# Decoder layer, self-attention part: row sums of the value codes in place of one of the two offset products, exponent sums in PSUM, the negated maximum taken straight and later, query and key codes read where they lie

## The edit

The value codes of all keys are summed once for each batch: 32 products of 512 columns with a one-column selector (`pick`) put the sums of 16 half rows in PSUM bank 3 (each twice, on partitions 0 to 15 and 32 to 47), ACT copies them as bf16, DVE subtracts on the second set, so that high and low part are both kept. In the attention-value products one product a pair of heads, of `v_sums` with a column of `minus` repeated 256 times, replaces the two with `minus`. The accumulated sums of the exponentials go to PSUM banks 6 and 7, and the dot products use three slots of two banks. The negated maximum is taken from the row maximum itself without rounding it first, and two codes later. The second set of staging copies is gone. At the end of the softmax stage the smallest sum is sent to PE before the last reciprocal and scale. Three integer conversions of late weights go from DVE to ACT, and the filler products (`keep_clock`) are two of 128 columns where there was one of 256.

```diff
             sp.wait_ge(sem("dots_max_unit"), B * DOT_UNITS + 2 * STAGES)
-            for s in range(STAGES):
-                stage_group("codes", s, s)
             sp.wait_ge(sem("xbv_rows"), 1)
             sp.dma_start(bv_dram, xbv_rows).then_inc(sem("xm_saved"), 16)
             sp.wait_ge(sem("xm_saved"), 32)
             for grp in range(B * GROUPS):
-                if grp + STAGES < B * GROUPS:
-                    stage_group("codes", grp + STAGES, grp % STAGES)
                 if grp >= 2:
                     transpose_group(grp - 2)
...
+            link(pl.memset(pick[:], 0.0))
+            pl.memset(pick[:, 15:16], 1.0)
+            pl.memset(pick[:, 47:48], 1.0)
+            link(pl.memset(minus[:], 0.0))
+            link(pl.affine_select(out=minus[:], in_=minus[:], compare_op=ALU.not_equal, fill=-OFFSET,
+                                  base=0, pattern=[[-1, 2 * B]], channel_multiplier=1))
+            pl.affine_select(out=minus[:], in_=minus[:], compare_op=ALU.not_equal, fill=-OFFSET,
+                             base=-32, pattern=[[-1, 2 * B]], channel_multiplier=1).then_inc(sem("ctx_ones"), 1)
...
             def keep_clock(n, bank):
 
-                for _ in range(n):
-                    mm(ps[:, bank, 0:N], ones_bf[:], minus[:])
+                for _ in range(2 * n):
+                    mm(ps[:, bank, 0:P], ones_bf[:], ones_bf[:])
...
-            def dots_unit(u, slot):
-
-                cq, st = u % 2, stage[:, u // 2]
+            def dots_unit(u, slot, st):
+
+                cq = u % 2
...
-            with pe.Fori(0, B) as b:
-                for u in range(DOT_UNITS):
-                    if u % 2 == 0:
-                        pe.wait_ge(sem(f"staged_codes{u // 2}"), b * 16 + 16)
-
-                    pe.wait_ge(sem("y_ready_u"), b * DOT_UNITS + u + 1)
-                    dots_unit(u, u % DOT_RING).then_inc(sem("dots_codes_unit"), 1)
-            pe.wait_ge(sem("exp_done"), B * DOT_UNITS + 2)
-            keep_clock(26, 1)
-            across(0, diag, 1)
-            keep_clock(18, 1)
-            pe.wait_ge(sem("attn_scale"), 1)
-
-
+            for unit in range(B * DOT_UNITS):
+                pe.wait_ge(sem("y_ready_u"), unit + 2)
+                dots_unit(unit, unit % CODE_RING, qk[:, unit // DOT_UNITS, unit // 2 % GROUPS]).then_inc(sem("dots_codes_unit"), 1)
             pe.wait_ge(sem("cast_v"), len(QKV_CODE_DVE))
             pe.wait_ge(sem("cast_a"), CODE_UNITS - len(QKV_CODE_DVE) + 4)
+            pe.wait_ge(sem("ctx_ones"), 2)
+            pe.wait_ge(sem("y_ready_u"), B * DOT_UNITS + 2)
+            for row in range(2 * B):
+                b, half = row // 2, row % 2
+                for mc in range(2):
+                    last = mm(ps[:, 3, :], pick[:, 15 - row:143 - row],
+                              v_codes[:, 2 * b + mc, half * BANK:(half + 1) * BANK],
+                              row == 0 and mc == 0, row == 2 * B - 1 and mc == 1)
+            last.then_inc(sem("sums_ps"), 1)
+            pe.wait_ge(sem("exp_done"), B * DOT_UNITS + 2)
+            keep_clock(24, 2)
+            across(0, diag, 1)
+            keep_clock(20, 2)
+            pe.wait_ge(sem("attn_scale"), 1)
+            pe.wait_ge(sem("v_sums"), 1)
...
                     pair = 2 * g + pj
                     cols = slice(pj * N, (pj + 1) * N)
-                    for mc in range(2):
-                        mm(ps[:, bank, cols], v_codes[:, 2 * b + mc, pair * P:(pair + 1) * P], minus[:],
-                           mc == 0, False)
+                    row = 2 * b + pair // 4
+                    mm(ps[:, bank, cols], v_sums[:, (pair % 4) * P:(pair % 4 + 1) * P],
+                       minus[:, row:row + 1].to_broadcast((P, N)), True, False)
...
+            act.sem_inc(sem("row_inv"), 2)
             with act.Fori(0, B) as b:
                 for u in range(DOT_UNITS):
-                    unit = b * DOT_UNITS + u
+                    unit, bank = b * DOT_UNITS + u, SUM_BANK + (u // 2) % 2
+                    act.wait_ge(sem("neg_max"), unit + 1)
+                    act.wait_ge(sem("fine"), unit + 1)
                     if u % 2 == 0:
-                        act.wait_ge(sem("neg_max"), b * 4 + u // 2 + 1)
-                    act.wait_ge(sem("fine"), unit + 1)
+                        act.wait_ge(sem("row_inv"), b * GROUPS + u // 2 + 1)
                     for pos in range(4):
                         ins = sc.activation(e_ring[:, u % 4, pos], y_ring[:, u % 4, pos], ACT.Exp,
                                             scale=scale_reg, bias=neg_max[:, u % 4, pos:pos + 1],
-                                            accum_out=row_sums[:, bass.ds(unit * 4 + pos, 1)])
+                                            accum_out=ps[:, bank, bass.ds(b * 16 + u // 4 * 8 + u % 2 * 4 + pos, 1)])
                     ins.then_inc(sem("exp_done"), 1)
 
+
+            act.wait_ge(sem("sums_ps"), 2)
+            sc.activation(v_sums, ps[:, 3, :], ACT.Copy).then_inc(sem("sums_kept"), 1)
+
+            def late_integers():
+                act.wait_ge(sem("late_max"), 4)
+                for last in range(B * GROUPS - FINE_RING, B * GROUPS):
+                    act.wait_ge(sem(f"transposed{last % FINE_RING}"), 16 + 16 * (last // FINE_RING))
+                sc.activation(w_out_i.rearrange("p j d -> p (j d)"), w_out_f.rearrange("p j d -> p (j d)"), ACT.Copy,
+                              scale=i4[:, 3:4]).then_inc(sem("w_out_i"), 1)
+                sc.activation(w1_i.rearrange("p j d -> p (j d)"), w1_f.rearrange("p j d -> p (j d)"), ACT.Copy,
+                              scale=i2w[:, 0:1]).then_inc(sem("mlp_i"), 1)
+                sc.activation(w2_i, w2_f, ACT.Copy, scale=i2w[:, 1:2]).then_inc(sem("mlp_i"), 1)
 
             act.wait_ge(sem("fine"), B * DOT_UNITS + 4)
...
-            def codes(unit, half, k, heads):
-
-                slot = 2 * half + k
+            def codes(unit, heads):
+
+                half, k, bank = unit // 2 % 2, unit % 2, 2 * (unit % CODE_RING)
                 for pos in heads:
                     ins = ve.tensor_tensor_reduce(
-                        y_ring[:, slot, pos], ps[:, 2 * slot + pos // 2, (pos % 2) * N:(pos % 2 + 1) * N], shift,
+                        y_ring[:, unit % 4, pos], ps[:, bank + pos // 2, (pos % 2) * N:(pos % 2 + 1) * N], shift,
                         col("g_dots"), -3.0e38, ALU.add, ALU.max, row_max[:, half, 4 * k + pos:4 * k + pos + 1])
                 if heads[-1] == 3:
                     ins.then_inc(sem("y_ready_u"), 1)
 
+            def minus_max(unit):
+
+                half, k = unit // 2 % 2, unit % 2
+                dve.wait_ge(sem("y_ready_u"), unit + 5)
+                ts(neg_max[:, unit % 4], row_max[:, half, 4 * k:4 * k + 4], col("ns_dots"), None, ALU.mult)\
+                    .then_inc(sem("neg_max"), 1)
+
             def row_reciprocal(grp, half):
 
                 dve.wait_ge(sem("exp_done"), 2 * grp + 6)
-                ve.reciprocal(row_inv[:, half], row_sums[:, 8 * grp:8 * grp + 8]).then_inc(sem("row_inv"), 1)
+                ve.reciprocal(row_inv[:, half], ps[:, SUM_BANK + grp % 2, grp // 2 * 8:grp // 2 * 8 + 8])\
+                    .then_inc(sem("row_inv"), 1)
 
             def row_scale(grp, half):
 
-                dve.wait_ge(sem("row_inv"), grp + 1)
+                dve.wait_ge(sem("row_inv"), grp + 3)
                 ts(r_now[:, 2 * half:2 * half + 2].rearrange("p u h -> p (u h)"), row_inv[:, half], FINE, None,
                    ALU.mult).then_inc(sem("row_scale"), 2)
 
             def step(grp, half, new, old):
 
-                dve.wait_ge(sem("y_ready_u"), 2 * grp + 6)
                 if new:
                     dve.wait_ge(sem("dots_codes_unit"), 2 * grp + 4 + 2 * STAGES)
-                ts(row_code[:, half], row_max[:, half], WHOLE, -WHOLE, ALU.add, ALU.add).then_inc(sem("row_code"), 1)
-                if new:
                     if old:
                         dve.wait_ge(sem("exp_done"), 2 * grp + 3)
-                    codes(2 * grp + 2, 1 - half, 0, (0,))
-                dve.wait_ge(sem("row_code"), grp + 1)
-                ts(neg_max[:, 2 * half:2 * half + 2].rearrange("p u h -> p (u h)"), row_code[:, half],
-                   col("ns_dots"), None, ALU.mult).then_inc(sem("neg_max"), 1)
+                    codes(2 * grp + 2, (0, 1))
+                dve.wait_ge(sem("y_ready_u"), 2 * grp + 6)
+                ts(neg_max[:, 2 * half:2 * half + 2].rearrange("p u h -> p (u h)"), row_max[:, half],
+                   col("ns_dots"), None, ALU.mult).then_inc(sem("neg_max"), 2)
                 if new:
-                    codes(2 * grp + 2, 1 - half, 0, (1, 2, 3))
+                    codes(2 * grp + 2, (2, 3))
                 if old:
                     row_reciprocal(grp - 1, 1 - half)
                 if new:
-                    codes(2 * grp + 3, 1 - half, 1, (0,))
+                    codes(2 * grp + 3, (0,))
                 if old:
```

(74 more changed lines are left out.)

## The computation

```python
qkv = fq_floor(fq_floor(h) @ fq_round(w_qkv))       # s * integer codes
q, k, v = split into 16 heads of 64
dots = fq_floor(einsum('bhnd,bhmd->bhnm', q, k) * temp)
attn = fq_floor(softmax(dots, axis=-1))
out  = einsum('bhnm,bhmd->bhnd', attn, v)
out  = fq_floor(fq_floor(out) @ fq_round(w_out))
# fq_floor: s = power of two from max|x| over the whole tensor; clip(floor(x / s), -128, 127) * s
```

## The kernel as it stood

| | before |
|---|---|
| median of 3 runs | 450.24 us (449.84 to 450.7) |
| the profiled execution | 449.56 us, its span 447.8 us |
| PE busy | 273.3 us (61%), 1924 matmuls |
| DVE busy | 400.0 us (89%) |
| ACT busy | 343.5 us (77%) |
| POOL busy | 146.1 us (33%) |
| chain that ended last | DVE 33%, ACT 30%, PE 20%, issue 14% |

### Its profile

How to read it: one execution, slowest core, us unless ns; L and a number is a source line. 1 busy time by engine, 2 the same in 40 slices (tenths; PEclk the granted TensorE clock), 3 DMA queues, 4 the chain that set the end, 5 groups by cost and what they waited for, 6 DMA issues and landing times.

```text
span 447.8 us, 7542 instructions
## 1 busy us (share of the span) xinstructions
PE 273.3 (61%) x1924; PEld 136.7 (31%) x1924; DVE 400.0 (89%) x1294; ACT 343.5 (77%) x797; POOL 146.1 (33%) x322
## 2 busy tenths in 40 slices
PE   6778988987777733233323323189997787266461
PEld 4544434443222210000000000053343675142361
DVE  5878998878799999999999999949986988988987
ACT  2699976888999937999999999946766846548233
POOL 2400000001000003999999999980000005530020
PEclk9999999999555555555555555579999999588687
DMA  7700000000454431899899989693001300000002
GB/s 266 176 0 1 1 0 1 25 23 26 187 187 183 169 127 38 187 189 212 199 201 210 202 193 201 129 207 57 1 1 40 122 0 2 1 0 0 1 0 96
DMA packets 84250, 43.26 MB, mean 97 GB/s; under 512 B 69095, under 2 KB 74487, under 8 KB 84090
## 3 DMA queue, kind: packets, MB, share of 16 engines
q1 hardware_dynamic: 82650, 42.69, 37.5%
q10 hardware_dynamic: 1568, 0.21, 0.3%
HBM read 7.75 MB, written 1.58 MB: 21 GB/s over the span
## 4 chain that ended last, share of the span: by engine, by line
DVE 33%; ACT 30%; PE 20%; issue 14%; ACTq 2%; DMA 1%; DVEq 0%; SPq 0%
ACT mem L980 21%; PE ps L476 19%; DVE d_max L1110 5%; DVE mem L1107 4%; DVE mem L1277 3%; DVE mem L1528 3%; ACT mem L910 2%; ACT mem L946 2%; DVE m L1671 2%; DVE m L1672 2%; ACTq L980 1%; DMA mem<-in_x 1%; DVE mem L1535 1%; ACT mem L926 1%; DVE m L1110 1%
## 5 line engine op out<-in xcount | busy, mean ns | idle before, releaser
L476 PE MATMUL ps<-mem 64*128 64x256 bf16 (+5 forms) x1188 | 174.3, 346 | 104.0 <-DVE row_max L1362 80.0
L980 ACT ACTIVATE mem<-mem,neg_max 128x256 f32<-128x256 int16 x256 | 125.8, 493 | 8.1 <-DVE neg_max L1106 8.1
L476 PEld LDWEIGHTS ps<-mem 64*128 64x128 bf16 (+3 forms) x1188 | 67.0, 116 | 191.1 <-DVE row_max L1362 108.6
L1362 DVE CUSTOM_DVE_ANT_0 mem<-ps,fold,c 128x256 int16<-128x256 f32 x256 | 110.8, 470 | 0.3 <-DVE fold L1107 0.2
L432 POOL TENSOR_SCALAR mem<-mem,r_now 128x256 int16<-128x256 f32 x176 | 81.4, 482 | 72.7 <-DVE r_now L1106 72.6
L476 PE MATMUL ps<-minus,ones_bf 128*128 128x256 bf16 x383 | 58.5, 301 | 33.3 <-ACT mem L980 9.3
L476 PEld LDWEIGHTS ps<-minus,ones_bf 128*128 128x128 bf16 x383 | 41.0, 108 | 55.0 <-ACT mem L946 11.7
L1277 DVE TENSOR_TENSOR mem<-mem 128x1024 bf16<-128x1024 bf16 x78 | 50.0, 682 | 4.0 <-ACT mem L910 3.0
L980 ACT ACTIVATION_READ_ACCUMULATOR mem<-mem,neg_max x256 | 47.9, 187 | 0.0
L926 ACT ACTIVATE mem<-ps 128x1024 bf16<-128x1024 f32 x48 | 45.4, 1036 | 2.0 <-PE ps L476 1.0
L1110 DVE TENSOR_REDUCE d_max<-ps 128x1 f32<-128x1024 f32 (+1 forms) x33 | 37.8, 1150 | 3.1 <-PE ps L476 3.0
(11 more groups left out here) (209 smaller groups left out, 364.6 us busy)
## 6 DMA issues: line engine op xcount, KB each, us to landing
mem<-mem SPq DMA_DIRECT2D x64, 256.0 KB, 2.3
mem<-in_L_attn_w_qkv SPq DMA_DIRECT2D x1, 1536.0 KB, 8.6
mem<-in_x SPq DMA_DIRECT2D x4, 256.0 KB, 4.5
mem<-in_x SPq DMA_DIRECT2D x1, 1024.0 KB, 5.6
out<-mem SPq DMA_DIRECT2D x4, 256.0 KB, 2.2
xattn_matrix<-mem SPq DMA_DIRECT2D x1, 512.0 KB
mem<-in_L_attn_w_out SPq DMA_DIRECT2D x1, 512.0 KB, 4.5
mem<-in_L_ffn_W SPq DMA_DIRECT2D x2, 256.0 KB, 4.7
```

What stands on the lines that cost most here:

```text
L476: return te.matmul(o_, l_, r_, start=start, stop=stop)
L980: ins = sc.activation(e_ring[:, u % 4, pos], y_ring[:, u % 4, pos], ACT.Exp, scale=scale_reg, bias=neg_max[:, u % 4, pos:pos + 1], accum_o ...
L1362: ins = ve.tensor_tensor_reduce(y_ring[:, slot, pos], ps[:, 2 * slot + pos // 2, (pos % 2) * N:(pos % 2 + 1) * N], shift, col("g_dots"), - ...
```

## Forecast, written ahead of the run

ACT was taken to bound the softmax stage and PE the attention-value stage; -0.3 - 6.7 + 0.3 + 0.7 (PE starved) + 0.5 = -5.5 us gave 444.7 us, range 439.5 to 448.3 us.

## On the chip

The edit saved 1.6% of the run time.

| | before | after |
|---|---|---|
| median of 3 runs | 450.24 us (449.84 to 450.7) | 442.44 us (442.16 to 443.14) |
| the profiled execution | 449.56 us, span 447.8 us | 442.16 us, span 440.4 us |
| DVE busy | 400.0 us | 397.1 us |
| ACT busy | 343.5 us | 339.8 us |
| matmuls | 1924 | 2265 |

The ratio is 0.9836, with a 95% interval of 0.982 to 0.9851: 7.8 us less. The two traces can be laid side by side at five points.

What follows compares the result with a forecast made beforehand.

Steps and rivals of the forecast that it cites:

- the main term: Attention-value products: 64 of 384 products go, 60 of them ahead of the chain's last absolute value, saving 6.7 us.
- nearly full there and to just keep up: Attention-value stage: DVE, which waits for PE there, loses 1.5 us of conversions and should just keep up.
- No shorter pitch from sums in PSUM: Softmax stage: exponentials stay 0.491 us apart, as the next already starts inside the accumulator's 187 ns read.
- The softmax stage: ACT works without a pause and sets the limit, DVE just below it; only about 0.3 us is saved.
- The start: Softmax start: first exponential about 1.8 us sooner, then ACT idles for units 2 and 3's maximum; about 0.3 us kept.
- The copies and the rounding: Softmax stage: 32 staging copies and the maximum's rounding, both off ACT's list, are worth almost nothing.
- The step to the first product: Before attention-value products: last reciprocal, scale and a subtraction precede the scale, POOL's last group starts later; start costs 0.3 us.
- The tail: Behind the attention-value products: filler products of 128 columns may add 0.5 us.

## Review

### Why the prediction was right

The time, 442.44 us, lies 2.3 us under the 444.7 us that were forecast, within the range, and the main term held in its mechanism. Three others missed, and two of these misses worked against each other.

**The main cause** is the offset product that is gone, forecast at 6.7 us of TensorE less 0.7 us in which it would starve. From the first attention-value product to the last absolute value it took 41.08 us before and 35.23 after, 5.85 us less. TensorE's busy time in that stretch fell by 6.36 us, and it stood idle for 0.51 us, 0.17 of it near the start and 0.32 behind the weight conversions, where before it had no idle time. The product that replaces the two, with one column repeated 256 times as its moving side, runs at the pace of the others: five products took 0.55 us. With the two products a pair of heads put back and the value sums left out, that stretch took 41.22 us and the kernel 448.66 us, 6.2 us more. Not all of the 6.2 us is the product's: in the traces 2.29 us of the difference stood ahead of the last exponential already, where the negated maximum was held longer (see the softmax stage below), and 4.17 us arose between the last exponential and the last absolute value. That is still the largest part of the 7.8 us.

VectorE was forecast to be nearly full there and to just keep up. It worked without a pause from 298.34 to 321.9 us and then waited 1.27 us for an absolute value that ScalarE made behind the three conversions it took over (319.86 to 322.1 us). With two products the conversions on ScalarE alone didn't shorten the stretch (41.22 us); whether one product would have done so with the conversions left on VectorE was not tried.

**No shorter pitch from sums in PSUM** was wrong, and it is the step that failed. It was argued that the next exponential starts inside the 187 ns of the accumulator's read, so that where the read puts its result is hidden. The exponentials went from 0.491 to 0.452 us from start to start. With the sums put back into SBUF alone they were at 0.491 us, ScalarE had no idle time again, and the kernel took 445.36 us, 2.9 us more. What an overlapped instruction costs is the distance it adds between two starts: 0.09 us before (read at 225.13, next exponential at 225.22) and 0.05 after (168.63 to 168.68), and the read itself starts 0.40 us behind its exponential in both. The Trainium skill, ScalarE: Activation LUTs, section Step-by-step: what each stage is for, says of the destination of an ACTIVATE that ScalarE writes to PSUM faster than to SBUF. For the destination of the accumulator the trace agrees, as the shortest accumulator read is 0.150 us into PSUM and 0.184 us into SBUF.

**The softmax stage** was forecast to give 0.3 us and gave 3.38. The start was sized right: the first exponential came 1.96 us sooner, ScalarE then idled 1.51 us, and 0.41 us was left when it went on. The rest is the pitch. It did not give all that 256 exponentials of 0.039 us less would, an estimate of 10 us, because a new limit came at once. Eight exponentials would need 3.62 us, but a group of two units, which has eight, took 3.84 us (3.92 before, both from the starts of 27 or 28 reciprocals in a row). GpSimd's eight scalings take 3.65 us, then it mostly waits 0.19 us for the row scale of the next eight, and VectorE had no idle time. Small instructions of VectorE are held while GpSimd works, that is, they take longer than they need: the row scale took 0.53 us in nine of 28 groups and the negated maximum up to 1.43 us, where they need 0.17 and 0.22. With only the reciprocals moved to PSUM, no row scale of 29 took over 0.161 us and every negated maximum was held instead, so of the two only the one whose input and output both lie in SBUF was held. Not each such instruction is: the reciprocal, from SBUF to SBUF in the kernel before, took 0.19 to 0.20 us each time, and at the longer pitch, with the exponential sums put back into SBUF, row scale and negated maximum took 0.17 and 0.24 us from 185 us on. With the rounding put back, neither of the two was held, only the rounding (0.34 us for 0.17), and a group took 3.87 us. No run at the shorter pitch was without a hold, so what the holds cost, and what exactly sets the 3.84 us, stays open. The Trainium skill, SBUF — State Buffer, section SBUF: two separate sides, calls the pair of ports that VectorE's two-port modes and GpSimd share an exclusive lock held for a whole instruction; that agrees with the holds of up to 0.54 us, about one scaling of 0.46, while the holds of over 0.9 us went past more than one, and there the measurement decides.

**The copies and the rounding**, forecast at almost nothing: with the 32 copies back alone the kernel took 443.53 us, with the rounding back alone 443.41 us. Both intervals overlap that of the change, so these differences, 1.1 and 1.0 us, were not told from zero.

**The step to the first product** was forecast to get 0.3 us longer and got 2.39 us longer: 4.75 us from the last exponential before, 7.14 after. TensorE's value sums ran until 294.07 us and the fillers behind them until 296.6 us, so the smallest sum was carried across late; the prediction had let the sums run beside the exponentials without asking what stood behind them on TensorE's list. With 40 fillers fewer the first product came 1.2 us sooner and the kernel took 442.58 us, no less, since VectorE then waited 0.90 us for GpSimd's last scalings and the stretch of the products grew to 36.44 us. So those fillers cost nothing, and the step and the products can't be priced apart: what the one gives, the other takes. From the last exponential to the last absolute value, which holds both, it took 45.83 us before and 42.37 after, 3.46 us less, where the terms had promised 5.7.

**Luck.** Against the forecast, the softmax stage gave 3.1 us more, the stretch from the last exponential to the last absolute value 2.2 us less, and what follows 1.1 us more. Two misses of over 2 us offset each other in great part, so the total is closer than its terms.

**The tail** behind the last absolute value was forecast to lose 0.5 us to the fillers of 128 columns and was 0.56 us shorter. The fillers cost nothing on the chain: from the output scale to the quantised input of the MLP every piece started 7.02 us sooner, to 0.03 us, though 48 fillers took 2.84 us, 0.059 us each. The distance from the last absolute value to the end was between 105.9 and 106.9 us over all these traces, so the 0.56 us can't be laid to any part of the change.

### What to carry to other kernels

Read the cost of an overlapped instruction as the distance it adds between two starts, and try its destination by a run: 0.039 us for each of 256 exponentials shortened a stage by about 3 us. When an engine that had no idle time gets faster, look for the limit behind it before counting the gain; here 0.08 us of 0.31 us a group of eight was left. A delay at the head of a stage costs only what the other engines' own limits don't absorb; compare two kernels at points on both sides of such a boundary, not at the boundary.

### What the runs showed of the hardware

- An accumulator of ScalarE that goes to PSUM instead of SBUF shortens the distance between two exponentials of 256 elements from 0.491 to 0.452 us within a unit of four.
- A VectorE scaling of 8 elements a partition from SBUF to SBUF (the negated maximum) was up to 1.43 us long in the kernel after, and 1.84 us with the staging copies put back, instead of 0.22 us while GpSimd made scalings back to back: past several scalings of 0.46 us, not just the one under way. With its input in PSUM a scaling of the same size (the row scale) was held in none of 29 groups. This is the timeline of the kernel after:

```profile
248.70 2.76 POOL L439 TENSOR_SCALAR mem<-mem,r_now 128x256 int16<-128x256 f32 x6
...
249.37 1.38 DVE L1136 TENSOR_SCALAR neg_max<-row_max,c 128x8 f32<-128x8 f32 x1
...
250.95 0.51 ACT L995 ACTIVATE mem<-mem,neg_max 128x256 f32<-128x256 int16 x1 [0.71 <-DVE neg_max L1136]
```

- How often such long holds came differed between kernels whose softmax stages have the same instructions (four of 29 negated maxima over 0.9 us in the kernel after, eight of 28 with the two offset products put back), so part of the difference between two traces of this stage is the rhythm that it fell into. What chooses the rhythm was not tried.
